# A graph-attention kernel: TensorE's program loops over single heads instead of pairs of heads

### What does this kernel compute?

```python
h = jnp.maximum(_layernorm(x, axis=-1), 0.0)
h = (h @ W).reshape(n, HEADS, OUT_DIM)
e_src = jnp.einsum('nhd,hd->nh', h, a_src)
e_dst = jnp.einsum('nhd,hd->nh', h, a_dst)
scores = leaky_relu(e_src[:, None, :] + e_dst[None, :, :], 0.2)
scores = jnp.where((adj > 0)[:, :, None], scores, -jnp.inf)
alpha = jax.nn.softmax(scores, axis=1)
out = x + jnp.einsum('ijh,jhd->ihd', alpha, h).reshape(n, HEADS * OUT_DIM)
```

### What was edited?

In the row blocks TensorE's program no longer uses the shared loop over pairs. It has a loop over the 4 heads of a block, whose body is one first pass and one loop of three passes. The other engines' programs keep the loop over pairs. The matmuls, their order and all waits and signals are the same. TensorE's code of a block then holds two written-out passes instead of four.

```diff
@@ -812,7 +812,11 @@
                         if prep and tt % 4 == 1:
                             transpose_adj(n + NT // 2, tt // 4)
 
-                heads(pe, ib, lambda g, odd: None, at_body)
+                with pe.Fori(0, H) as h:
+                    g = ib * H + h
+                    at_body(0, g, 0, True)
+                    with pe.Fori(1, NB) as tb:
+                        at_body(0, g, tb, False)
 
             blocks(pe, body)
 
```

### What did one profiled run look like?

The page is one execution under the profiler, slowest core; times in us unless marked ns, Lnnn a source line. Parts: engine busy times, 40 slices in busy tenths (PEclk is TensorE's granted clock), DMA queues, the critical chain, the costliest instruction groups (busy, mean ns, idle before and its releaser), DMA issues.

```text
span 2390.9 us, 96402 instructions
## 1 busy us (share of the span) xinstructions
PE 2105.7 (88%) x35416; PEld 2073.0 (87%) x35416; DVE 2052.8 (86%) x3451; ACT 1923.9 (80%) x2131; POOL 185.5 (8%) x175
## 2 busy tenths in 40 slices
PE   2760399999999999999999999989999999999998
PEld 1540399999999999999999999989999999999997
DVE  6679798998899898888989898998989898887776
ACT  1544588888888898887978888898888888889896
POOL 0002100000001000010001000000000000000000
PEclk9995699999999999999999999999999999999999
DMA  6865676676766666666666666666666666663332
GB/s 236 281 204 200 225 227 203 205 224 198 222 216 209 206 216 210 217 205 203 219 201 215 207 211 213 218 213 207 214 208 219 203 220 200 217 195 95 91 99 76
DMA packets 371383, 481.15 MB, mean 201 GB/s; under 512 B 19712, under 2 KB 284416, under 8 KB 371200
## 3 DMA queue, kind: packets, MB, share of 16 engines
q1 hardware_dynamic: 365056, 461.46, 60.6%
q0 software_dynamic: 6144, 16.79, 2.7%
HBM read 451.50 MB, written 26.67 MB: 200 GB/s over the span
## 4 chain that ended last, share of the span: by engine, by line
PE 64%; issue 11%; ACT 9%; DVE 9%; DMA 5%; DVEq 1%; ACTq 1%; SPq 0%; POOL 0%; POOLq 0%
PE acc L807 58%; ACT plus L410 7%; DMA wslot<-pack 5%; PE tp L742 4%; DVE nat L492 2%; ACT accs L428 2%; PE acc L762 1%; DVE minus L647 1%; DVE accs L691 1%; DVE accs L687 1%; PE acc L749 1%; DVE plus L639 1%; DVE accs L696 1%; DVE plus L624 1%; DVEq L588 0%
## 5 line engine op out<-in xcount | busy, mean ns | idle before, releaser
L410 ACT ACTIVATE plus<-srep,wslot 128x1024 int8<-128x1024 f32 x1664 | 1754.9, 1142 | 291.6 <-DMA wslot<-pack 253.2
L807 PE MATMUL acc<-wslot,plus 128*128 128x130 f16 x16384 | 1910.1, 222 | 38.5 <-DVE minus L647 37.3
L807 PE MATMUL acc<-wslot,minus 128*128 128x130 f16 x16384 | 1926.0, 222 | 0.1
L807 PEld LDWEIGHTS acc<-wslot,plus 128*128 128x128 fp8e5 x16384 | 1491.6, 99 | 45.0 <-issue 44.6
L807 PEld LDWEIGHTS acc<-wslot,minus 128*128 128x128 fp8e5 x16384 | 1490.5, 99 | 0.0
L639 DVE SCALAR_TENSOR_TENSOR plus<-plus,wslot,adjT 128x512 uint32<-128x512 uint32 x1024 | 738.3, 746 | 221.6 <-ACT plus L410 213.0
L647 DVE TENSOR_SCALAR minus<-plus 128x512 uint32<-128x512 uint32 x1024 | 390.6, 420 | 36.0 <-PE acc L807 36.0
L492 DVE TENSOR_SCALAR nat<-raw 128x2048 uint8<-128x2048 int32 x256 | 313.2, 1224 | 1.3 <-DMA raw<-in_adj_dram 1.3
L624 DVE TENSOR_SCALAR plus<-srep,wslot 128x1024 uint8<-128x1024 f32 x384 | 295.1, 769 | 0.0
L323 POOL DMA_DIRECT2D out_dram<-osb x64 | 88.8, 1392 | 1800.5 <-DVE osb L709 951.9
L742 PE MATMUL tp<-identb,nat 128*128 128x128 bf16 x2048 | 156.8, 220 | 26.9 <-DVE nat L492 26.9
(11 more groups left out here) (88 smaller groups left out, 420.4 us busy)
## 6 DMA issues: line engine op xcount, KB each, us to landing
raw<-in_adj_dram SPq DMA_DIRECT2D x516, 512.0 KB, 4.8
wslot<-pack SPq DMA_DIRECT2D x516, 277.0 KB, 3.1
srep<-srow SPq DMA_DIRECT2D x33, 512.0 KB, 5.1
pack<-wslot SPq DMA_DIRECT2D x16, 554.0 KB, 3.1
pack<-raw SPq DMA_DIRECT2D x16, 554.0 KB, 3.4
adjT<-in_x_dram SPq DMA_DIRECT2D x4, 2048.0 KB, 17.5
osb<-in_x_dram POOLq DMA_DIRECT2D x64, 128.0 KB, 4.7
out_dram<-osb POOLq DMA_DIRECT2D x64, 128.0 KB, 4.5
```

Of the source, the lines that this page charges most:

```text
L410: ins = act.activation(cm[:, :, b].bitcast(mybir.dt.int8), srep[:, odd, :], ACT.Identity, bias=kd[:, 2 * k + b:2 * k + b + 1], scale=HUGE)
L807: ins = pe.matmul(group(i), rows, wts[:, 2 * k + b, m, 0:GW], start=False, stop=False, skip_group_check=True)
```

### What were the times without the change?

| | before |
|---|---|
| median of 3 runs | 2391.85 us (2390.43 to 2394.43) |
| the profiled execution: time, span | 2392.47 us, 2390.9 us |
| PE (TensorE matmul) busy | 2105.7 us, 88% |
| PEld (TensorE weight load) busy | 2073.0 us, 87% |
| DVE (VectorE) busy | 2052.8 us, 86% |
| ACT (ScalarE) busy | 1923.9 us, 80% |
| L807 matmuls, both masks | 32768, 222 ns each, overlapping |
| DMA, mean | 201 GB/s |
| queue q8, instruction | 171 packets, 2.80 MB |
| granted TensorE clock, mean | 0.958 |

### Faster or slower?

New time over old: 0.9752, so faster.

| | before | after |
|---|---|---|
| median | 2391.36 us (2390.43 to 2394.43, 4 runs) | 2332.76 us (2330.35 to 2333.99, 4 runs) |
| ratio, 95% interval | 1 | 0.9752 [0.9735, 0.9768] |
| profiled execution: time, span | 2392.47 us, 2390.9 us | 2333.99 us, 2332.4 us |
| granted TensorE clock, mean | 0.958 | 0.974 |
| queue q8, instruction | 171 packets, 2.80 MB | 10 packets, 0.16 MB |

What follows compares the result with a forecast made beforehand. TensorE was taken to bound the row blocks. Removing one code-fetch gap per pair, 4 us for each of about 15 pairs, saves 60 us: 2332 us, range 2295 to 2372.

Steps and rivals of the forecast that it cites:

- the fetch of code after the jump back: TensorE's idle 3.93 and 3.59 us at two head starts: code no longer on chip, not VectorE's mask.
- Whether the code of one head fits: TensorE's row blocks: about five packets, reached back over by the outer jump, still fit on chip; 0.74 for faster.
- The sum: Row blocks: one gap per pair goes, 4 us for each of about 15 pairs, 60 us, giving 2332 us.
- the masks that ran ahead: Middle head, after a gap: masks were ahead, set beside time lost to the low clock; 65.3 us start to start.
- two lengths of a pair: Row blocks, from three heads: 134.2 us a pair before, 130.2 us after as two heads at 65.1.
- ScalarE and VectorE may keep part of it: Row blocks: these engines, no longer given time to catch up, may keep part of the 60 us; no size given.
- The other side: Row blocks: five packets do not fit, every head has a gap, a pair takes 138.2 us, about 2455 us; slower 0.22.

### Why was the prediction right?

The change made the kernel 58.6 us faster, 2391.4 to 2332.8 us, ratio 0.9752 [0.9735, 0.9768], because TensorE's code for the row blocks now stays on chip: 10 packets of code are transferred instead of 171. The forecast was 2332 us.

**The cause.** In the kernel before, TensorE stood idle for 3.4 to 4.4 us at 14 starts of a pair of heads. The prediction read two of these gaps as the fetch of code after the jump back. The profile named VectorE's mask for 11 of the 14, but in all 14 the masks had been ready before TensorE fell idle, and one packet of code was transferred. That the fetch is the cause is shown. With the loop over pairs kept and its code made short, the ratio is 0.9748 [0.9714, 0.9782] and the gaps are gone. With the loop over heads kept and its code made long (four passes written out), there are 30 gaps, 345 packets and 1.0183 [1.0145, 1.0221]. With a whole block written out, 156 packets of code are transferred, but only the 6 jumps back to absent code have a gap.

**Whether the code of one head fits.** This was the open step, given three chances in four. It fits: no code moved from 600 to 2080 us. The margin is small. With one more pass written out in the loop over heads the gaps are back in the first seven blocks (9 packets a head, ratio 1.0127 [1.0091, 1.0163]) and absent in the last, whose passes are shorter. The Trainium skill, "Runtime: NRT & Kernel Launch", section "Instruction fetch mechanics", gives TensorE 128 KiB of instruction memory in blocks of 16 KiB, which is 8. The traces agree: packets are 2.80 MB / 171 = 16.4 KB, a loop over heads of about 5 of them stays, and one that fetches 9 for each head does not. The same section says that a jump stalls when its target is outside a window of two blocks. Here a jump back over one head's code, about 5 packets, finds it in place, so in that the measurement differs.

**The sum.** The prediction took 4 us for each of about 15 pairs, 60 us. Measured were 14 gaps at 4.2 us each; the last block is entered by falling through into its own code. That the 4 us came out is partly luck. The prediction let a gap of 3.8 us vanish and took the low clock after it and the masks that ran ahead as nearly equal (0.2 us net). Measured for each of the 14 gaps, 3.8 us of gap went, 0.7 us came back as short waits at the changed kernel's head starts, 1.9 us of busy time went with the low clock, and 0.8 us came back as waits for masks. The prediction's two lengths of a pair were also off together, because they came from three heads only. It took 134.2 us for a pair before and 130.2 after. Over the first 27 heads a pair took on average 2 x (2074.44 - 279.13) / 27 = 133.0 us before, and 2 x (2018.83 - 279.50) / 27 = 128.8 us after. The difference, 4.2, was as forecast.

**What a gap costs.** The gap of 3.8 us is not the price. In total, idle time at head starts fell by 43.7 us and PE's busy time, with fewer matmuls at the low clock, by another 27.2 us. Waits for masks inside the heads took back 11.2 us, which is the "ScalarE and VectorE may keep part of it" of the prediction. The clock's part comes from the idle time and not from the fetch. With the code on chip and TensorE made to wait for later masks at each head, the granted clock fell to 0.50, the level of 1.2 GHz, and each gap of 4.9 us cost 4.7 us. The Trainium skill, "TensorE: Matmul & The Clock Gate", "Part 1: The HAM clock gate", says that the low clock is the default and that activity lifts it. These runs agree: in the row blocks the granted clock fell only after TensorE had been idle, and it came back to 1.00 while the matmuls ran.

**The other side.** The prediction's strongest rival was code of one head that does not fit, a gap at every head, and 2455 us. The kernel with four passes written out in the loop over heads is that case: 1.0183 x 2391.4 = 2435 us. The rival's price was somewhat high mainly because of the one head it was read from. It put 65.3 us for a head after a gap and 3.8 us for the next gap, 69.1 us from start to start. In the kernel before, the 13 heads that began with a gap ahead of the last block took 64.5 us on average. With 3.8 us that is 68.3, and the kernel with gaps at every head took 68.3 us from start to start over its first 27 heads, on a chip that was 0.4% slower.

### What carries over to other kernels?

Look at the instruction queue in stretches, not as a total. If it moves code in every pass of an outer loop and TensorE stands still for 3 to 4 us where that loop jumps back, a shorter loop body helps: here, two pass bodies instead of four took 2.5% off with no change to the work. Writing more out is safe only as long as all that the jump goes back over stays on chip. A releaser that had been done well before the engine fell idle is not what ended the wait.

### What did the runs show of the hardware?

- A jump back to absent code cost TensorE 3.1 to 4.6 us of idle time, whether the loop fetched 9 or 11 packets a head. In the changed kernel a head start whose code is on chip showed 0.2 to 0.3 us within a block (once 0.53), and about 0.7 us at the end of a block. With the short loop over pairs it was some 0.4 us within a pair, 0.8 at the end of a pair and 1.2 at the end of a block.
- Code in a straight line brought no gap at a head start: with a block written out, the whole program moved 156 packets of 16 KB, and head starts inside a block had waits of 0.84 us at most. Whether its transfers cost something elsewhere is open, since this kernel's waits for masks were 10.1 us longer than with short code.
- The clock did not fall after every gap: in the kernel before it fell after 12 of the 14, and stayed at 1.00 after those that ended at 678.55 and 2262.36 us (3.49 and 3.65 us).
- The low clock also follows some waits for masks inside a head. In the changed kernel a wait of 2.11 us is followed by a granted clock of 0.58, by the timeline of PE and the windows view, while three others of 2.07 to 2.10 us are not followed by a lower clock:

```profile
1387.64 0.27 PE L807 MATMUL acc<-wslot,plus 128*128 128x130 f16 x1 [2.11 <-DVE minus L647]
```

```profile
1387.00:1391.00 4.00, 3.36 (x32) 3.39 (x33) 4.00 (x9) 4.00 (x5) 0.54 (x1) 0.58 0.23 78
```
